# Ternary weights turned by transposing DMAs and quantised in place, with the helpers of the first FFN block moved

**Profile.** The page is one execution under the profiler, slowest core; times in us unless marked ns, Lnnn a source line. Parts: engine busy times, 40 slices in busy tenths (PEclk is TensorE's granted clock), DMA queues, the critical chain, the costliest instruction groups (busy, mean ns, idle before and its releaser), DMA issues.

```text
span 499.7 us, 7316 instructions
## 1 busy us (share of the span) xinstructions
PE 481.2 (96%) x2122; PEld 268.3 (54%) x2122; DVE 313.8 (63%) x521; ACT 208.9 (42%) x288; POOL 194.3 (39%) x166
## 2 busy tenths in 40 slices
PE   8999999999998788799999999999999999999997
PEld 3445444455443333488544458844446874444785
DVE  4999988899689988932577761057775114545311
ACT  3777667676875576421234330024332003333100
POOL 2222212244057576652266561045565103454300
PEclk9999999999998999899999999999999999999999
DMA  7344454432121121014111110101111100000011
GB/s 181 107 92 105 91 118 106 84 86 42 22 44 22 21 33 30 0 21 108 40 21 21 21 22 21 43 21 21 21 21 21 42 21 22 0 0 0 1 42 42
DMA packets 25103, 22.21 MB, mean 44 GB/s; under 512 B 13824, under 2 KB 17920, under 8 KB 25088
## 3 DMA queue, kind: packets, MB, share of 16 engines
q1 hardware_dynamic: 19584, 15.73, 11.1%
q0 software_dynamic: 5504, 6.29, 8.7%
HBM read 20.97 MB, written 4.19 MB: 50 GB/s over the span
## 4 chain that ended last, share of the span: by engine, by line
PE 79%; DVE 7%; issue 7%; ACT 3%; DMA 2%; POOL 1%; DVEq 0%; ACTq 0%; SPq 0%; POOLq 0%
PE pair L803 33%; PE acc L822 23%; PE acc L737 10%; PE pair L721 10%; DVE w_q L499 3%; ACT half_b L334 1%; DMA X<-x 1%; PE w_bank L729 1%; PE acc L712 1%; DVE w_q L504 1%; DVE h L652 1%; DMA w_in<-w_proj 1%; ACT silu L417 1%; PE w_bank L831 1%; DVE w_q L512 1%
## 5 line engine op out<-in xcount | busy, mean ns | idle before, releaser
L803 PE MATMUL pair<-x2T,WT 128*128 128x512 f16 (+1 forms) x1024 | 226.2, 383 | 0.0
L803 PEld LDWEIGHTS pair<-x2T,WT 128*128 x1024 | 100.5, 99 | 121.1 <-issue 5.0
L292 POOL TENSOR_TENSOR sq_acc<-sq_acc,silu 128x512 f32<-128x512 f32 x64 | 99.2, 1551 | 125.9 <-ACT silu L417 125.9
L822 PE MATMUL acc<-WpT,h_hi 128*128 128x512 f32 x256 | 100.9, 394 | 0.0
L822 PE MATMUL acc<-WpT,h_lo 128*128 128x512 f32 x256 | 99.7, 390 | 0.0
L652 DVE TENSOR_TENSOR h<-silu,pair 128x512 f32<-128x512 f32 x64 | 43.9, 686 | 49.8 <-PE pair L803 44.1
L417 ACT ACTIVATE silu<-h 128x512 f32<-128x512 f32 x64 | 40.2, 628 | 82.3 <-DVE h L652 82.3
L402 ACT ACTIVATE silu<-pair 128x512 f32<-128x512 f32 x64 | 37.9, 591 | 85.0 <-PE pair L803 85.0
L737 PE MATMUL acc<-scores,VT 128*128 128x512 f32 x128 | 58.4, 599 | 0.4 <-DVE X L473 0.4
L721 PE MATMUL pair<-C,normed 128*128 128x512 f32 x128 | 57.7, 593 | 0.2 <-DVE normed L468 0.2
L695 DVE SCALAR_TENSOR_TENSOR X<-acc,inv_rms,X 128x512 f32<-128x512 f32 (+1 forms) x16 | 12.0, 751 | 69.4 <-PE acc L822 64.4
(11 more groups left out here) (58 smaller groups left out, 393.4 us busy)
## 6 DMA issues: line engine op xcount, KB each, us to landing
X<-x SPq DMA_DIRECT2D x16, 256.0 KB, 2.9
C<-ctx SPq DMA_DIRECT2D x16, 256.0 KB, 2.7
w_in<-w_gate_up POOLq DMA_DIRECT2D x16, 256.0 KB, 3.9
out<-X SPq DMA_DIRECT2D x16, 256.0 KB, 2.0
w_in<-w_proj POOLq DMA_DIRECT2D x8, 256.0 KB, 4.0
x2T<-x_parts SPq DMA_TRANSPOSE x12, 3.0
```

Of the source, the lines that this page charges most:

```text
L292: nc.gpsimd.tensor_tensor(sq_acc[:, :], sq_acc[:, :], silu[cc % 2][:, :], ALU.add).then_inc(acc_ready, 1)
L803: last = nc.tensor.matmul(pair[p][:, side, :], w[:, k * P:(k + 1) * P], rows, start=(k == 0 and part == 0), stop=(k == KD - 1 and part == 1))
L822: last = nc.tensor.matmul(acc[u % 2][:, :], rows[:, c, u * P:(u + 1) * P], WpT[:, c, :], start=(c == 0 and part == 0), stop=(c == HC - 1 a ...
```

**Old kernel.**

| | before |
|---|---|
| time of the profiled execution | 501.44 us |
| its span | 499.7 us |
| TensorE busy | 481.2 us, 96% |
| VectorE busy | 313.8 us, 63% |
| ScalarE busy | 208.9 us, 42% |
| GpSimd busy | 194.3 us, 39% |
| TensorE in 20-120 us (attention) | 100.0 of 100 us |
| TensorE, VectorE in 180-190 us (first FFN block) | 7.89, 8.91 of 10 us |
| TensorE turning weights, whole kernel | 192 matmuls, 14.9 us |

**Computes.**

```python
# x, ctx: (16, 128, 512) f32; w_gate_up: (4096, 512) f32; w_proj: (512, 2048) f32
def ternary_quant(w, g=64):
    w = w.astype(bfloat16); w_g = w.reshape(-1, g)
    scale = clip(mean(abs(w_g), axis=-1, keepdims=True), 1e-08, None)
    q = clip(round(w_g / scale), -1, 1)
    w_hat = (q * scale).reshape(w.shape)
    return w + stop_gradient(w_hat - w)          # in bf16: (w_hat - w), then + w

def xattn(Q, K, V):                              # per batch b, 128 x 512 each
    score = sigmoid(einsum('bdn,bdm->bnm', Q, K) / sqrt(128))
    return einsum('bvn,bnm->bvm', V, score)

def ffn(x, w_gate_up, w_proj):
    gate, up = split(einsum('bsd,hd->bsh', x, ternary_quant(w_gate_up)), 2, axis=-1)
    h = silu(gate) * up                          # (16, 128, 2048)
    return einsum('bsh,dh->bsd', rms_norm(h), ternary_quant(w_proj))

x = x + xattn(layernorm(x), ctx, ctx)
x = x + ffn(layernorm(x), w_gate_up, w_proj)
```

**Patch.** The raw bf16 weights are turned by a transposing DMA on SyncE's queue before they are quantised, straight to where gate and up use them (the projection's pieces go to eight temporary places and are copied to WpT once quantised). With the groups then lying along the partitions, ScalarE takes the magnitudes, TensorE sums each group and spreads the mean in two 512-column matmuls with a block matrix of 1/64, ScalarE copies these scales out of PSUM, and VectorE makes six passes: floor, minus, mask, plus, keep, sign. The reduction on VectorE and the transposes and copies of the quantised weights go away. The schedule is spread by tables: 19 of 24 steps are complete by the end of attention, and the rest of the passes follow the first 12 chunks of the first FFN block. In that block VectorE computes h_lo, and the squares are added up by accumulating DMAs from SBUF to SBUF, one per chunk, into two sums by turns; ScalarE's next silu into the same buffer waits for the DMA. The loops of attention and of the first block are unrolled. The diff cut to its core; long removed stretches, which the listing above shows, are left out:

```diff
-    LOOPED = LN2_AT // 2 * 2
+    STEPS_OF_SLOT = {2: (0,), 3: (1, 2), 4: (3,), 5: (4, 5), 6: (6,), 7: (7, 8), 8: (9,), 9: (10, 11), 10: (12,),
+                     11: (13,), 12: (14,), 13: (15, 16), 14: (17,), 15: (18,), 16: (19,)}
+    PASSES_OF_SLOT = (0, 0, 0, 6, 15, 24, 33, 42, 51, 60, 69, 76, 83, 90, 98, 106, 115)
+    PASSES_OF_CHUNK = (118, 120, 123, 126, 129, 132, 134, 136, 138, 140, 142, 144)
+    STEPS_OF_CHUNK = {0: (20, 0), 1: (20, 1), 2: (21, 0), 3: (21, 1), 4: (22, 0), 5: (22, 1), 6: (23, 0), 7: (23, 1)}
...
-        wg_rows = w_gate_up.rearrange("(n t p) d -> n p t d", t=2, p=P)
+        wg_rows = w_gate_up.rearrange("(t n p) d -> n p t d", t=2, p=P)
         wp_rows = w_proj.rearrange("(j p) (f c) -> f j p c", p=P, c=W_COLS)
         WP_STEPS = wp_rows.shape[0] * wp_rows.shape[1]
         STEPS = GU_STEPS + WP_STEPS
+        ATTENTION_STEPS = 20
+        Q_OPS = 5
+        def turned(n):
+            if n < GU_STEPS:
+                return WT[:, 2 * n:2 * n + 2, :].rearrange("p a n -> p (a n)")
+            return wp_turned[n - GU_STEPS]
+        def buffer_of(n):
+            return n % 4 if n < ATTENTION_STEPS else n % 2
+        def passed(n, op):
+            return n * Q_OPS + op
+        def last_user(n):
+            return n - 4 if n < ATTENTION_STEPS + 2 else n - 2
...
+            def turn(n):
+                sp.wait_ge(w_in_landed[n % 2], 16 * (n // 2 + 1))
+                sp.dma_start_transpose(turned(n).rearrange("p (a r) -> p a r", r=P),
+                                       w_in[n % 2][:, :]).then_inc(w_turned[n % 2], 16)
+            load_x(0, 0)
+            load_ctx(0, 0)
+            load_x(1, 1)
+            load_ctx(1, 1)
+            for b in range(2, B):
+                load_x(b, b % 2)
+                for n in STEPS_OF_SLOT[b]:
+                    turn(n)
+                load_ctx(b, b % 2)
+            for n in range(ATTENTION_STEPS - 1, STEPS):
+                turn(n)
...
+            def load_w(n):
+                wait(pool, w_turned[n % 2], 16 * (n // 2))
+                if n < GU_STEPS:
+                    dst, src = w_in[n % 2][:, :].rearrange("p (t d) -> p t d", t=2), wg_rows[n]
+                else:
+                    dst, src = w_in[n % 2][:, :], wp_rows[n % 2, (n - GU_STEPS) // 2]
+                pool.dma_start(dst, src).then_inc(w_in_landed[n % 2], 16)
...
+            def square_sum(c):
+                pool.wait_ge(sq_ready, c + 1)
+                if c < 2:
+                    pool.dma_start(sq_sums[c % 2][:, :], silu[c % 2][:, :]).then_inc(sq_summed[c % 2], 16)
+                else:
+                    pool.wait_ge(sq_summed[c % 2], 16 * (c // 2))
+                    pool.dma_start(sq_sums[c % 2][:, :], silu[c % 2][:, :], accum_op=ALU.add).then_inc(sq_summed[c % 2], 16)
...
-                        if first:
-                            pool.wait_ge(hh_ready, g + 1)
-                            nc.gpsimd.tensor_tensor(row(h_lo, j * PER_J + cc), h[cc % 2][:, :],
-                                                    row(h_hi, j * PER_J + cc).bitcast(F32),
-                                                    ALU.subtract).then_inc(hl_ready, 1)
                         pool.wait_ge(sq_ready, g + 1)
-                        pool.wait_ge(acc_ready, g + (b + 1) * ZEROED)
+                        pool.wait_ge(acc_ready, g + b * ZEROED - HC)
...
+                    load_w(STEPS - 2)
+                    load_w(STEPS - 1)
+                    for c in range(HC):
+                        square_sum(c)
...
+            def magnitudes(n):
+                act.wait_ge(w_turned[n % 2], 16 * (n // 2 + 1))
+                if last_user(n) >= 0:
+                    act.wait_ge(wsum_done, last_user(n) * 2 + 2)
+                    act.wait_ge(w_step, passed(last_user(n), 4))
+                nc.scalar.activation(w_abs[buffer_of(n)][:, :], turned(n), ACT.Abs).then_inc(wabs_ready, 1)
+            def scale_out(n, part):
+                act.wait_ge(wsum_done, n * 2 + part + 1)
+                if last_user(n) >= 0:
+                    act.wait_ge(w_step, passed(last_user(n), Q_OPS))
+                nc.scalar.activation(w_scale[buffer_of(n)][:, part * D:part * D + D], w_bank[:, :],
+                                     ACT.Copy).then_inc(wscale_ready, 1)
+            WP_OUT_AT = (0, 1, 3, 5, 7, 10, 13)
+            def wp_out(i):
+                act.wait_ge(w_quant, GU_STEPS + i + 1)
+                j, f = i // 2, i % 2
+                dst = WpT[:, CPS * f:CPS * (f + 1), j * P:(j + 1) * P]
+                nc.scalar.activation(dst, turned(GU_STEPS + i).rearrange("p (c d) -> p c d", d=P),
+                                     ACT.Copy).then_inc(wp_ready, 1)
...
-                if not isinstance(b, int) or b >= 2:
-                    wt_out(b - 2)
+                    if len(steps) == 2:
+                        scale_out(steps[0], i)
+                if len(steps) == 1:
+                    scale_out(steps[0], 0)
                 if ln2_slot(b - 2) and b < LAST:
                     xt_out(b - 2 - LN2_AT, b - 2 - LN2_AT)
...
+                for n in STEPS_OF_SLOT.get(b + 1, ()):
+                    magnitudes(n)
+                if len(steps) == 2:
+                    scale_out(steps[1], 0)
+                if steps:
+                    scale_out(steps[-1], 1)
...
-                        act.wait_ge(acc_ready, g + (b * ZEROED + 1))
+                        if not first:
+                            act.wait_ge(acc_ready, g + b * ZEROED - (HC + 1))
+                        elif j * PER_J + cc >= 2:
+                            act.wait_ge(sq_summed[p], 16 * ((j * PER_J + cc) // 2))
                         nc.scalar.activation(silu[p][:, :], pair[p][:, 0, :], ACT.Silu,
                                              scale=1.0 / X_SCALE).then_inc(silu_ready, 1)
...
+                        c = j * PER_J + cc
+                        if first and 1 <= c <= len(STEPS_OF_CHUNK):
+                            scale_out(*STEPS_OF_CHUNK[c - 1])
                         act.wait_ge(h_ready, g + 1 + FREE)
                         if first:
                             nc.scalar.activation(row(h_hi, j * PER_J + cc), h[p][:, :], ACT.Copy).then_inc(hh_ready, 1)
                         nc.scalar.activation(silu[p][:, :], h[p][:, :], ACT.Square).then_inc(sq_ready, 1)
+                        if first and c in (1, 3, 5):
+                            magnitudes(ATTENTION_STEPS + (c + 1) // 2)
+                        if first and c in WP_OUT_AT:
+                            wp_out(WP_OUT_AT.index(c) + 1)
...
+            def q_floor(n):
+                scale = w_scale[buffer_of(n)]
+                dve.wait_ge(wscale_ready, n * 2 + 2)
+                nc.vector.tensor_scalar(scale[:, :], scale[:, :], BF16_1E8, None, ALU.max).then_inc(w_step, 1)
+            def q_minus(n):
                 wait(dve, w_quant, n)
...
+                dve.wait_ge(w_step, passed(n, 1))
+                nc.vector.tensor_tensor(w_diff[:, :], w_scale[buffer_of(n)][:, :], w_abs[buffer_of(n)][:, :],
+                                        ALU.subtract).then_inc(w_step, 1)
+            def q_mask(n):
+                dve.wait_ge(w_step, passed(n, 2))
+                nc.vector.tensor_tensor(w_scale[buffer_of(n)][:, :], w_abs[buffer_of(n)][:, :], w_diff[:, :],
+                                        ALU.is_gt).then_inc(w_step, 1)
+            def q_plus(n):
+                dve.wait_ge(w_step, passed(n, 3))
+                nc.vector.tensor_tensor(w_diff[:, :], w_diff[:, :], w_abs[buffer_of(n)][:, :], ALU.add).then_inc(w_step, 1)
+            def q_keep(n):
+                dve.wait_ge(w_step, passed(n, 4))
+                nc.vector.tensor_tensor(w_diff[:, :], w_diff[:, :], w_scale[buffer_of(n)][:, :], ALU.mult).then_inc(w_step, 1)
+            def q_sign(n):
+                dve.wait_ge(w_step, passed(n, 5))
+                nc.vector.scalar_tensor_tensor(turned(n).bitcast(U32), turned(n).bitcast(U32), 0x80008000,
+                                               w_diff[:, :].bitcast(U32), ALU.bitwise_and,
                                                ALU.bitwise_or).then_inc(w_quant, 1)
+            def quantise(first, end):
+                for i in range(first, end):
+                    n, op = divmod(i, Q_OPS + 1)
+                    if op == 0:
+                        q_floor(n)
+                    elif op == 1:
+                        q_minus(n)
+                    elif op == 2:
+                        q_mask(n)
+                    elif op == 3:
+                        q_plus(n)
+                    elif op == 4:
+                        q_keep(n)
+                    else:
+                        q_sign(n)
...
+            nc.vector.memset(group_mean[:, :], 0.0).then_inc(group_mean_made, 1)
+            dve.wait_ge(group_mean_made, 1)
+            for g in range(P // GROUP):
+                nc.vector.memset(group_mean[g * GROUP:(g + 1) * GROUP, g * GROUP:(g + 1) * GROUP],
```

(153 more changed lines are left out.)

240 lines of the change are left out of this document (62 added, 178 removed).

**Forecast.** The prediction took TensorE to bound the kernel nearly everywhere, with its one large idle stretch in the first FFN block. It summed 501.4 - 13.0 - 4 + 1.5 + 1.5 + 2.5 to 490 us, range 484 to 502.

**After the run.** Run time went down by 2.4%.

The changed kernel takes 488.94 us, the median of four runs (487.7 to 491.5), against 501.47 us beside it. The ratio is 0.9757 with a 95% interval of 0.9716 to 0.9798: 12.5 us faster. Its runs scatter by 3.8 us, those of before by 0.14 us here and by up to 2.9 us beside the kernels of the experiments.

What follows compares the result with a forecast made beforehand.

Steps and rivals of the forecast that it cites:

- 13.0 us of waits gone: First FFN block: nearly all of TensorE's nine waits for VectorE's last quantising pass, 13.0 us in all, should go.
- the prediction's first reason: First FFN block: GpSimd's arithmetic leaves, beside which a VectorE pass takes 2.03 us instead of 0.68 us alone.
- 1.5 for chunks with three passes on VectorE: First FFN block: 1 to 2 us of waits kept while three VectorE passes go into a chunk.
- 2.5 for square sums and ScalarE's uneven chunks: First FFN block: 2 to 3 us of loss from the accumulating DMAs' buffer circle and ScalarE's uneven chunks.
- 1.5 for attention: Attention: VectorE's load rises, to nine passes in some slots; TensorE still sets the pace, with 1 to 2 us of new waits.
- the doubtful part: First FFN block: silu, h, h_hi, square, then a 4.5 us accumulating DMA just fit two chunks, 7.1 us, per buffer.
- The prediction's strongest way to a slower kernel: First FFN block: accumulating DMAs take about 9 us, the circle 11.7 us for two chunks; about 521 us; slower's chance 0.13.
- The 4 us taken off TensorE's own work: TensorE: 192 transposes of 14.9 us give way to 48 matmuls of 512 columns, 10.6 us, 4 us less.

**Why the prediction of 490 us was right, and where its terms were not.**

**The main cause.** The first FFN block was paced by VectorE, and the change takes VectorE's load there below TensorE's. Before, two chunks with one quantising step took 9.7 us (six of the seven intervals between turns of weights; the first took 7.8). VectorE was busy 8.6 us of them and waited for ScalarE in most of the rest; TensorE needs 7.4 us (32 matmuls at 0.216 us and a turn of weights of 0.45 us). After, the 16 chunks take 61.7 us instead of 75.7. That is more than the whole gain of 12.5 us. The prediction had named this stage and this cause, but had looked for 9 us there: 13.0 us of waits gone and 4 us come back.

**What brought the load down** are three parts, and beside the first of them the other two can stand in for each other, as the runs show (the kernel before: 501.3 us). The first is the new form of a step: raw weights turned by DMA, groups summed on TensorE and six passes on VectorE. The second is the move of the helpers, h_lo and the sum of squares in that block, away from GpSimd's arithmetic. The third is the move of steps into attention. The late schedule is a variant of the changed kernel in which three steps fewer are summed in attention, so that 47 of the 144 passes are left to the first FFN block instead of 29:

| steps in the first FFN block | h_lo and squares on GpSimd | h_lo on VectorE, squares by DMA |
|---|---|---|
| old form, nine of them | 501.3 | 493.8 |
| new form, late schedule, 47 passes left | 494.0 | 487.4 |
| new form, schedule of the change, 29 passes left | 488.6 | 488.9 |

The new form of a step with the late schedule is worth 7.3 us with the helpers on GpSimd, and the helpers' move is worth 7.5 us with the old form; together they give 13.9 us, nearly the sum. Each has a reason in the traces. A step in the old form costs VectorE 1.2 us for the reduction, 0.4 for the magnitudes, 0.2 for the scales and 3.4 for five passes, 5.2 us, and its first pass also waits for scales spread by ScalarE. In the new form it is one pass of 0.42 and five of 0.69 us, 3.9 us, with reduction and magnitudes gone to TensorE and ScalarE. And beside GpSimd's arithmetic a VectorE pass over two SBUF tensors takes 1.6 to 2.2 us instead of 0.69: with the late schedule and the helpers on GpSimd, VectorE was busy 9.7 to 9.8 of each 10 us, without them 7.4 to 8.4.

Moving the steps into attention is a third way to the same end: once it is done, the helpers' place makes no difference (488.6 and 488.9 us), and once the helpers are moved, it is not needed (487.4 us with 47 passes left). So the prediction's first reason, that GpSimd's arithmetic leaves the block, is a real effect but brought nothing in the change as made, and neither did the crowding of attention; either would have been enough beside the new form. The late schedule still leaves less to the block than the kernel before (the sums of seven steps against nine steps turned there) and moves some of ScalarE's copies; how much of its gain is the form alone was not run.

That the two engines get in each other's way here is stated by the Trainium skill, SBUF — State Buffer, section "Who interferes with whom": a VectorE instruction with two SBUF inputs contends with a GpSimd instruction that reads SBUF. The traces agree: the first of the five two-input passes went from 0.69 us to 1.66 us when, in the late schedule, h_lo and the squares alone were put back on GpSimd.

**The waits.** The prediction took all 13.0 us of TensorE's waits away and gave 5.5 back: 1.5 for chunks with three passes on VectorE, 2.5 for square sums and ScalarE's uneven chunks, and 1.5 for attention. For the chunks that is 4.0 us, and 4.2 us were measured, but the two parts were off. Among the chunks TensorE never waited for a pass on VectorE, where 1.5 us had been set down. All 4.2 us were waits for ScalarE's copies of the scales; 3.05 of them come in the three chunks where ScalarE has both the magnitudes of a step and a copy of projection weights (1.04 us each) and reaches the next silu and the copy of scales too late, and 1.19 in one where it has the copy alone. That the sum of the two parts came out is luck. VectorE's list was shorter than predicted, too: h_lo, put at 1.03 us, takes 0.69 us in this block.

**The square sums, the doubtful part.** An accumulating DMA was taken at 4.5 us; it landed in 3.3. ScalarE waited 1.3 us for them in all, and with the squares alone back on GpSimd the time was 489.15 us against 488.94. The prediction's strongest way to a slower kernel, 521 us, would have needed 9 us a DMA. It was nearer in the kernel before with only the helpers moved: there one DMA of two stood behind a weight load, landed in 5.3 us, and ScalarE waited 7.5 us.

**The 4 us taken off TensorE's own work were wrong.** They came from 192 transposes with 14.9 us of busy time against 48 matmuls at 0.22 us. A group's busy time reaches into the time of the next group: eight transposes show 0.62 us, but the chunk behind them starts after 0.45 us. The sum compared busy time on one side with time from start to start on the other. Per step 0.45 us stand against 0.44 us for two 512-column matmuls. Both move the same 1,024 columns, and nothing was saved.

**What filled that gap was not in the sum.** In the kernel before, TensorE's clock was at 1.2 GHz in parts of the block (granted 0.52 in 156-158 us, after TensorE had been busy 1.73 us of the 4 before, and 7 matmuls in 2 us where there are 11 at 2.4 GHz). 16 chunks at 3.45 us, eight turns at 0.45 and 12.3 us of waits are 71.1 us of the 75.7; some 4.6 us are slow matmuls. These were slack in the block: with extra matmuls that kept the clock up there, its steps were still 9.7 us apart, and the kernel took 503.1 us. So the right term was not "the waits go" but "two chunks take 7.4 us instead of 9.7": eight times 2.3 us, less the 4.2 us of new waits, is roughly 14.2 us, and 14.1 were measured. The clock's fall inside the block is no separate gain of the change.

**Attention.** Put at 1.5 us of waits, it is 2.5 us longer, but mostly by work: ten more matmuls at 0.22 us, and 0.9 us more of waits, 0.8 of them for scales. That is 3.1 us; where the other 0.6 us were gained was not followed up.

**The total.** It came out close by errors of opposite sign: 4 us too much taken off TensorE's work and 1 us too little for attention, against 5 us too little from the block (9 predicted, 14.1 measured) and 0.5 us gained in the first projection. The stage and the mechanism were right; that 490 us lies 1 us from the measured 488.94 is luck.

**What to carry to other kernels.**

Where one engine waits for another once per period, take the gain from the two engines' time per period, not from the waits: slow or padded work on the waiting engine is slack as well, as long as it stays inside that stage. The padded kernel lost time behind it, where a longer wait was followed by 6 us of lower clock. Count what a group costs from its start to the start of the next, since busy time overlaps. And when a change has several parts that relieve the same engine, put each back alone and in pairs: here, beside the new form of a step, the helpers' move brought 6.7 us or nothing, depending on how many passes were left to the block.

**What the runs showed of the hardware that was not expected.**

An accumulating DMA from SBUF to SBUF of 256 KB landed in 3.3 us in the changed kernel (5.3 us where a weight load was issued just before it), while loads of 256 KB of f32 weights into bf16 from HBM landed in 3.9 to 4.9 us. A transposing DMA of the same step's bf16 tile takes 3.1 to 3.6 us beside the loads. The loads beside them got longer (X from 2.9 to 3.4 us, gate and up weights from 3.9 to 4.9 us), but TensorE hardly felt it: in 20-120 us of the changed kernel DMA is 57 to 87% busy where it was 32 to 51%, and TensorE is busy 99.0 of 100 us.
